# Attention by score and value matrices with the biases folded in, router weights spread by DMA through DRAM, and an unrolled loop with `down` one turn late

## The chip, the cores and the metric

One core of a Trainium2 chip. The metric is the device time in microseconds (us) of one execution; 180.87 is the median of three runs before (180.59 to 180.98).

## What is computed

Sixteen batch elements of 128 tokens with 128 features, and 120 context tokens each. Everything is fp32.

```python
xn = layernorm(x)
c2s = softmax((xn Wq_c + bq_c)(ctx Wk_s + bk_s)^T / sqrt(128)) (ctx Wv_s + bv_s)
s2c = softmax((ctx Wq_s + bq_s)(xn Wk_c + bk_c)^T / sqrt(128)) (xn Wv_c + bv_c)
s2c = interp_linear(s2c, 128)                     # from 120 to 128 rows
gate = sigmoid([c2s, s2c] Wg^T + bg)
x = x + gate * c2s + (1 - gate) * s2c
h = layernorm(x)
p = sigmoid(h gate_w + gate_b); values, experts = top_k(p, 2); values /= sum(values)
x = x + h + mlp(h, shared) + sum_k values_k * mlp(h, expert_k)   # 16 experts, 64 hidden each
```

## The kernel before, in words

The work is done in 8 groups of two batch elements, N = 256 tokens. Matmuls that matter for precision are made of three float32r matmuls on the high and low parts of both operands (`split3`); the others are fp32. For one group the attention makes four projections (`project`, 12 matmuls), scores, exps, values with the gate's weights multiplied in (`values`, 12 matmuls), the transposed probabilities (`probs_t`), and the mix (`mix`). Then a layernorm gives `h`, `transpose_h` its transpose, `logits` the router's scores. The experts are computed densely: chunk 0 of `gate_up` is the shared one, chunks 1 to 8 hold two experts each; ScalarE (ACT) applies silu, VectorE (DVE) multiplies into `mul`, GpSimd (POOL) multiplies by the token's router weight (`weigh`), and `down` adds nine chunks up in bank `Y`. The router weights come onto the rows by `spread`: TensorE (PE) multiplies a selection matrix by the transposed weights `wT`, and ACT copies the product from PSUM into `wbs`.

Each engine has its own program, written out by hand; semaphores order them. After a start that does group 0's attention and half of group 1's, a loop body `turn(g)` interleaves the experts of group f = g - 1 with the attention of group g and the projections of g + 1. It runs for g = 1 to 6 as a hardware loop, once more for g = 7 without a next group, and the last group's experts follow. In a turn, `down(f, c)` follows `gate_up(f, c)` within the same turn. The router of group g is worked out at the end of turn g, its weights are transposed in turn g + 1 after `gate_up(f, 3)`. On ACT, `ht_copy` and `ht_split` (the copies of the transposed h) and then `exps` of the next group end a turn; the next turn begins with `silu(f, 0)`. Exp and silu need different activation tables.

What the change and the steps below touch: `project` L843, `scores` L855, `values` L863, `probs_t` L872, `mix` L883, `transpose_h` L892, `logits` L900, `weights_t` L906, `gate_up` L822 to L824 (in `split3`), `spread` L931, `down` L944, and the PE order in `turn`; on ACT `exps` L363, `gate` L375, `ht_copy` L380, `silu` L389, `weights_rows` L398, `ffn_hi` L453; on DVE `ln1_apply` L512 (xn), `ln2_apply` L593 (h), `ht_rest` L599, `router_a` L614 and L620, `up_mul` L638, `finish` L646, `sigmoids` and `weights` L652 to L684; on POOL `ln2` L273, `mix` L282, `router` L293, `weigh` L304 and the low parts of the expert weights L328.

## Time and profile before

| | |
|---|---|
| median of three runs | 180.87 us (180.59 to 180.98) |
| span of the profiled execution, first to last instruction | 178.2 us |
| PE, DVE, ACT, POOL busy | 163.7, 132.8, 106.1, 82.9 us |
| transferred | 6.39 MB |

The profile has no time of its own for the profiled execution beside the span; the median is 2.67 us longer than that. Busy matmuls are pipelined, so PE's 92% is a share of time with a matmul under way, not of its peak. An fp32 matmul of 128 columns is two records, a float32r matmul or a transpose one.

### The profile page before, as it was taken

To read this page: it belongs to the slowest core of one execution; us is meant where nothing else is said; L and a number is where in the kernel's file an instruction comes from. 1 tells how busy PE (TensorE), PEld (TensorE's weight loads), DVE (VectorE), ACT (ScalarE), POOL (GpSimd) and SP (SyncE) were. 2 spreads that over 40 slices of the span, in tenths; PEclk is the share of its full clock that TensorE was granted. 3 is DMA by queue.
4 is the path that set the end of the run, shared out by engine and by line. 5 is a ranking of instruction groups with operands and counts; after the bars stand their busy time and mean duration, and the time that the engine had idled before them with its cause. 6 is when DMAs were issued, how large, how long until landed. Compare 5 with 4: busy or idle time off the path is not lost. (4 is left out here: it accounts for less than half of the span.)

```text
span 178.2 us, 4315 instructions
## 1 busy us (share of the span) xinstructions
PE 163.7 (92%) x1318; PEld 158.6 (89%) x1318; DVE 132.8 (75%) x464; ACT 106.1 (60%) x262; POOL 82.9 (47%) x123
## 2 busy tenths in 40 slices
PE   7796598799999999999999999999999999979994
PEld 7585498699899989998999989998999899979893
DVE  2599968986888678957896689766986789676622
ACT  3537145465685659555866577656954695643550
POOL 3226406375534654266435543556327642474380
PEclk9999879999999999999999999999999999999999
DMA  5998000001000000000000000000000001000100
GB/s 166 265 314 265 28 6 0 0 2 31 0 4 29 28 0 0 29 0 28 0 20 10 28 0 0 29 28 0 0 29 0 0 0 33 0 0 0 33 0 29
DMA packets 8880, 6.39 MB, mean 36 GB/s; under 512 B 744, under 2 KB 8232, under 8 KB 8872
## 3 DMA queue, kind: packets, MB, share of 16 engines
q1 hardware_dynamic: 8584, 5.89, 11.2%
q10 hardware_dynamic: 288, 0.39, 0.7%
q8 instruction: 4, 0.07, 0.1%
q14 instruction: 4, 0.03, 0.1%
HBM read 5.24 MB, written 1.05 MB: 35 GB/s over the span
## 5 line engine op out<-in xcount | busy, mean ns | idle before, releaser
L304 POOL TENSOR_TENSOR hid<-wbs,mul 128x256 f32<-128x256 f32 x56 | 40.1, 736 | 24.3 <-ACT wbs L398 15.3
L944 PE MATMUL Y<-wd,hid 128*128 128x128 f32 x288 | 41.3, 277 | 0.0
L389 ACT ACTIVATE sil<-GU 128x256 f32<-128x256 f32 (+1 forms) x72 | 26.8, 382 | 21.4 <-PE GU L824 20.5
L638 DVE TENSOR_TENSOR mul<-GU,sil 128x256 f32<-128x256 f32 x64 | 26.1, 420 | 16.0 <-ACT sil L389 16.0
L944 PEld LDWEIGHTS Y<-wd,hid 128*128 128x128 f32 x288 | 36.5, 191 | 0.1
L822 PE MATMUL GU<-hT_hi,wg_hi 128*128 128x256 f32 x64 | 19.7, 308 | 1.3 <-DVE hid L633 1.3
L398 ACT ACTIVATE wbs<-BV 128x512 f32<-128x512 f32 x29 | 17.3, 596 | 2.5 <-PE BV L931 2.4
L824 PE MATMUL GU<-hT_hi,wu_lo 128*128 128x256 f32 x64 | 18.0, 281 | 0.0
L822 PE MATMUL GU<-hT_hi,wu_hi 128*128 128x256 f32 x64 | 17.9, 280 | 0.0
L823 PE MATMUL GU<-hT_lo,wu_hi 128*128 128x256 f32 x64 | 17.9, 280 | 0.0
L823 PE MATMUL GU<-hT_lo,wg_hi 128*128 128x256 f32 x64 | 17.9, 280 | 0.0
L824 PE MATMUL GU<-hT_hi,wg_lo 128*128 128x256 f32 x64 | 17.9, 280 | 0.0
L288 POOL TENSOR_TENSOR x2h<-x,h 128x256 f32<-128x256 f32 x8 | 8.7, 1094 | 19.0 <-DVE yout L646 19.0
L293 POOL TENSOR_TENSOR ez<-inv_e,top 128x4 f32<-128x4 f32 x8 | 9.7, 1207 | 10.7 <-DVE top L620 10.7
L593 DVE TENSOR_SCALAR h<-x,mv,rs 128x128 f32<-128x128 f32 x16 | 10.7, 707 | 5.3 <-POOL rs L275 5.3
L931 PE MATMUL BV<-wT,sel 128*128 128x256 f32 x58 | 13.4, 313 | 0.0
L822 PEld LDWEIGHTS GU<-hT_hi,wg_hi 128*128 128x128 f32 x64 | 12.1, 189 | 1.5 <-DVE hid L633 1.5
L363 ACT ACTIVATE prob<-BQ,nmx 128x120 f32<-128x120 f32 (+1 forms) x32 | 11.2, 363 | 2.0 <-DVE nmx L539 2.0
L823 PEld LDWEIGHTS GU<-hT_lo,wg_hi 128*128 128x128 f32 x64 | 12.1, 190 | 0.0
L822 PEld LDWEIGHTS GU<-hT_hi,wu_hi 128*128 128x128 f32 x64 | 12.1, 189 | 0.0
L824 PEld LDWEIGHTS GU<-hT_hi,wu_lo 128*128 128x128 f32 x64 | 12.1, 189 | 0.0
L823 PEld LDWEIGHTS GU<-hT_lo,wu_hi 128*128 128x128 f32 x64 | 12.0, 188 | 0.0
(191 smaller groups left out, 453.2 us busy)
## 6 DMA issues: line engine op xcount, KB each, us to landing
out<-yout SPq DMA_DIRECT2D x8, 128.0 KB, 1.8
ctx_t<-ctx_in SPq DMA_DIRECT2D x8, 120.0 KB, 2.1
x_all<-x SPq DMA_DIRECT2D x1, 768.0 KB, 7.7
cst<-const_in SPq DMA_DIRECT2D x1, 520.0 KB, 7.2
wg<-wg_in SPq DMA_DIRECT2D x1, 512.0 KB, 6.6
wu<-wu_in SPq DMA_DIRECT2D x1, 512.0 KB, 6.6
wd<-wd_in SPq DMA_DIRECT2D x1, 512.0 KB, 7.9
aw<-attn_w SPq DMA_DIRECT2D x1, 384.0 KB, 4.6
```

The costliest lines, as they stand in the source:

```text
L293: nc.gpsimd.tensor_tensor(ez[:], inv_e[:], top[:, :, 0:2], ALU.pow).then_inc(s_ez, 1)
L304: nc.gpsimd.tensor_tensor(hid[:, c % RING, :], wbs[:, c - 1, :], mul[:, c % RING, :], ALU.mult).then_inc(s_hid, 1)
L363: nc.scalar.activation(prob[:, b, side, 0:k], BQ[:, (2 * b + side) * 128:(2 * b + side) * 128 + k], ACT.Exp, bias=nmx[:, b, side:side + 1] ...
L389: nc.scalar.activation(sil[0:p, c % GR, :], GU[c % GR][0:p, 0:N], ACT.Silu).then_inc(s_sil, 1)
L398: nc.scalar.activation(wbs[:, 2 * j:2 * j + 2, :].rearrange("p c n -> p (c n)"), SPREADB[j if last else 0][:], ACT.Copy).then_inc(s_wbs, 1)
L593: nc.vector.tensor_scalar(h[:, b, :], x2[:, b, :], mv2[:, b, 0:1], rs2[:, b:b + 1], ALU.subtract, ALU.mult).then_inc(s_h, 1)
L638: nc.vector.tensor_tensor(mul[:, c % RING, :], GU[c % GR][:, N:2 * N], sil[:, c % GR, :], ALU.mult)\
L822: mm(dst, w_hi, r_hi, start=True, stop=False)
L823: mm(dst, w_hi, r_lo, start=False, stop=False)
L824: return mm(dst, w_lo, r_hi, start=False, stop=True)
L931: prod = mm(SPREADB[j if last else 0][:, i * N:(i + 1) * N], sel[:, 2 * j + i, :], wT[:], start=True, stop=True)
L944: last = mm(Y[:, b * 128:(b + 1) * 128], src[:, b * 128:(b + 1) * 128], wd[:, c, :], start=(c == 0 and b == 0), stop=(c == NF - 1), skip_g ...
```

## The change

The scores are re-associated: `(xn Wq + bq)(ctx Wk + bk)^T` becomes `xT` times a projected context (`gk`), with matrices `at` worked out on the chip at the start and the biases folded in; what is constant along a softmax row is dropped. The values too: first the tokens are mixed by the probabilities (`mix_tokens`), then the value and gate matrices are applied (`mix`). The layernorm's mean is folded into the matrices, `xt` and `h` are made on ACT by an activation with a scale and a bias per row. `spread` and its copies on ACT are gone: `wT` is stored to a DRAM buffer `w_rows` and loaded back, 64 partitions at a time, into `wbs` (two transfers of 512 KB a group). Buffers of mul, hid0, h, hT and yout are doubled. All turns are unrolled, t = 0 to 7: turn t does `gate_up` of group t, `down` of group t - 1, the second half of the attention of t + 1 and the first half of t + 2. The router of group t now runs inside turn t. The core of the diff, PE first (the conditions that leave out what the first and last turns don't have are cut):

```diff
+            def project(g):
...
+                split3(BV[:, 0:N], at_hi[:, 0, :], at_lo[:, 0, :], c_hi[:], c_lo[:]).then_inc(s_g, 1)
+                split3(BK[:, N:2 * N], at_hi[:, 1, :], at_lo[:, 1, :], c_hi[:], c_lo[:]).then_inc(s_g, 1)
+            def mix_tokens(g):
...
+                for b in range(GB):
+                    mm(BT[:, b * 128:(b + 1) * 128], c_all[0:C, g * GB + b, :], pT[0:C, b, 0, :], start=True, stop=True)
+                for b in range(GB):
+                    last = mm(BT[:, N + b * 128:N + (b + 1) * 128], xt[:, g * GB + b, :], pT[:, b, 1, :], start=True, stop=True)
+                last.then_inc(s_z, 1)
             def mix(g, b):
...
-                mm(mix_bank(g, b)[:, 0:256], pT[0:C, b, 0, :], val[0:C, b, 0, :], start=True, stop=False, skip_group_check=True)
-                mm(mix_bank(g, b)[:, 128:256], pT[:, b, 1, :], val[:, b, 1, 128:256], start=False, stop=True,
-                   skip_group_check=True)
-                mm(mix_bank(g, b)[:, 256:384], pT[:, b, 1, :], val[:, b, 1, 0:128], start=False, stop=True,
-                   skip_group_check=True).then_inc(s_av, 1)
+                split3(MIXB[b][:, 0:256], z_hi[:, 0, at], z_lo[:, 0, at], wv_hi[:, 0, :], wv_lo[:, 0, :])
+                split3(MIXB[b][:, 128:384], z_hi[:, 1, at], z_lo[:, 1, at], wv_hi[:, 1, :], wv_lo[:, 1, :],
+                       first=False).then_inc(s_m, 1)
             def down(f, c):
                 if c == 0:
                     pe.wait_ge(s_mul, NF * f + 1)
-                    pe.wait_ge(s_y, f + 1)
+                    if 0 < f < NG - 1:
+                        pe.wait_ge(s_y, f)
...
+            for t in range(NG):
+                b, n, p = t + 1, t + 2, t - 1
+                gate_up(t, 0)
+                gate_up(t, 1)
...
+                    down(p, 0)
+                    probs_t(b)
+                gate_up(t, 2)
+                    transpose_ctx(n)
+                    transpose_x(n)
+                gate_up(t, 3)
+                weights_t(t)
+                    mix_tokens(b)
+                    down(p, 1)
+                gate_up(t, 4)
+                    project(n)
+                    down(p, 2)
+                    down(p, 3)
+                gate_up(t, 5)
+                    mix(b, 0)
+                    mix(b, 1)
+                    down(p, 4)
+                gate_up(t, 6)
+                    scores(n)
+                    down(p, 5)
+                gate_up(t, 7)
+                    down(p, 6)
+                gate_up(t, 8)
+                    transpose_h(b)
+                    down(p, 7)
+                    down(p, 8)
+                    logits(b)
+            for c in range(NF):
+                down(NG - 1, c)
 # SyncE
+            def weight_rows(g):
+                sp.wait_ge(s_wT, g + 1)
+                sp.dma_start(w_rows[g].rearrange("h (c n) -> (h c) n", c=CH), wT[:, g % 2, :]).then_inc(s_row, 16)
+                sp.wait_ge(s_row, 16 * (g + 1))
...
+                for half in range(2):
+                    sp.dma_start(wbs[64 * half:64 * half + 64, g % 2, :, :].rearrange("p c n -> p (c n)"),
+                                 w_rows[g, half].partition_broadcast(64)).then_inc(s_wb[g % 2], 16)
 # ACT, the end of turn t
+                silu(t, 6)
+                silu(t, 7)
+                    xt_apply(n + 1)
+                    h_apply(b)
+                silu(t, 8)
+                    ht_split(b)
+                    exps(n)
 # DVE, the begin of turn t
+                    finish(p - 1)
+                up_mul(t, 0)
+                router_top(t)
+                up_mul(t, 1)
+                router_index(t)
+                one_hot(t)
+                up_mul(t, 2)
+                sigmoids(t)
+                weights(t)
 # POOL, turn t
+                router(t)
+                    for c in range(1, CH + 1):
+                        weigh(p, c)
+                    mix_sum(b)
+                    ln2(b)
+                    residual(b)
+                    base(n)
 # the start: POOL
+            for n, (w, hi, lo) in enumerate(((wg, wg_hi, wg_lo), (wu, wu_hi, wu_lo))):
+                pool.wait_ge(s_hi, n + 2)
+                tt(lo[:], w[:], hi[:].bitcast(fp32), ALU.subtract).then_inc(s_lo, 1)
+            mix_sum(0)
 # the start: ACT
+            z_split(0)
+            ffn_hi(1)
+            gate(0, 0)
+            gate(0, 1)
+            ffn_hi(2)
+            exps(1)
+            h_apply(0)
+            xt_apply(2)
+            ht_split(0)
```

Three places of the new order, as the built programs have it. On ACT, the seam between two turns before (`hT_hi` is `ht_split`, `prob` are the exps, `sil` the first silus):

```order
L380 ACTIVATE hT<-BT 128x256 [waits h_transposed]
L387 REGISTER_ALU
L389 ACTIVATE sil<-GU 128x256 [waits gate_up_done]
L384 ACTIVATE hT_hi<-BT 128x256
L363 ACT_TABLE_LOAD
L363 ACTIVATE prob,rsum<-BQ,nmx 128x120 [waits neg_max]
L363 ACTIVATE prob,rsum<-BQ,nmx 128x128
```

and in the change:

```order
L406 ACTIVATE h<-x2,nb2,rs2 128x128 [waits shift2]
L406 ACTIVATE h<-x2,nb2,rs2 128x128
L423 ACTIVATE sil<-GU 128x256 [waits gate_up_done]
L411 ACTIVATE hT_hi<-BK 128x256 [waits h_transposed]
L412 ACTIVATE hT<-BK 128x256
L387 ACT_TABLE_LOAD
L387 ACTIVATE prob,rsum<-BQ,nmx 128x120 [waits neg_max]
L387 ACTIVATE prob,rsum<-BQ,nmx 128x128
L387 ACTIVATE prob,rsum<-BQ,nmx 128x120
L387 ACTIVATE prob,rsum<-BQ,nmx 128x128
L423 ACT_TABLE_LOAD
L423 ACTIVATE sil<-GU 64x256 [waits gate_up_done]
```

The two loads and the exps stand where they stood, but h itself and both copies of its transpose are now ahead of them. On DVE, the same seam in the change (`probn` is the normalising, `yout` is `finish`, `hid` the first product of the turn, `lg` and `top` the router):

```order
L563 TENSOR_TENSOR hT_lo<-BK,hT_hi 128x256 [waits hT_ready]
L531 RECIPROCAL rinv<-rsum 128x4 [waits exp_done]
L535 TENSOR_TENSOR probn<-prob,rinv 128x512 [waits probs_transposed,inv_sum]
L626 TENSOR_TENSOR yout<-Y,x2h 128x256 [waits x2h_ready,down_done]
L608 TENSOR_TENSOR hid<-GU,sil 64x256 [waits down_done,silu_done]
L567 TENSOR_TENSOR lg<-BT,brow 128x32 [waits router_logits]
L571 MAX top<-lg 128x8 [waits logits_biased]
```

Before, `lg` and `top` stood ahead of hT_lo, and `yout` between the router's last steps. On PE, the begin of turn 2 in the change (`Y<-wd,hid` is `down(1, 0)`, `BK<-cst,probn` is `probs_t`, `BV<-cst,wst` is `weights_t`), first up to the second wait:

```order
L733 MATMUL GU<-hT_hi,wu_lo 128x256
L857 MATMUL Y<-wd,hid 128x128 [waits y_ready,mul_done]
L857 MATMUL Y<-wd,hid 128x128
L782 MATMUL BK<-cst,probn 128x128 [waits hT_lo_ready,probs_normed]
L783 MATMUL BK<-cst,probn 128x128
```

and, after the two transposes of the next tokens and gate_up(2, 3), the third:

```order
L732 MATMUL GU<-hT_lo,wu_hi 128x256
L733 MATMUL GU<-hT_hi,wu_lo 128x256
L829 MATMUL BV<-cst,wst 32x128 [waits s2c_gated,weights_row]
L829 MATMUL BV<-cst,wst 32x128
L792 MATMUL BT<-pT,c_all 128x128 [waits logits_biased,pT_ready]
```

`down(1, 0)` waits for `y_ready`, which `yout` above gives; probs_t has moved from after `gate_up(f, 3)` to after `gate_up(t, 1)`; `weights_t` now waits for weights of the turn's own group.

## Rows read from the trace of the kernel before

**Rows 1.** The page, part 1: busy us, share of the span, instructions.

```profile
PE 163.7 (92%) x1318; PEld 158.6 (89%) x1318; DVE 132.8 (75%) x464; ACT 106.1 (60%) x262; POOL 82.9 (47%) x123
```

**Rows 2.** Stages: length; PE, PEld, DVE, ACT, POOL busy us (x records); clock; DMA.

```profile
0.00:30.30 30.30, 23.29 (x152) 21.38 (x153) 22.70 (x75) 13.27 (x33) 10.57 (x21) 0.94 0.52 153
89.30:108.44 19.14, 18.81 (x161) 18.49 (x159) 14.93 (x53) 12.96 (x33) 9.29 (x14) 1.00 0.04 13
163.27:178.20 14.93, 11.94 (x100) 11.36 (x98) 6.48 (x22) 5.80 (x14) 6.29 (x10) 1.00 0.06 19
```

**Rows 3.** Waits of PE: engine line, for whom, us in total, times, longest.

```profile
PE BT L892 <- DVE h L593: 3.2, 7, 1.1
```

**Rows 4.** The chain that ended last, then PE's timeline: start us, us, what.

```profile
169.16 0.12 PE GU L822
...
171.02 0.44 PE Y L944 x4
...
114.00 0.68 PE L883 MATMUL BT<-val,pT 120*128 120x256 f32 x2
...
114.88 0.49 PE L931 MATMUL BV<-wT,sel 128*128 128x256 f32 x2
```

**Rows 5.** ACT's timeline at the end of a turn.

```profile
105.56 1.28 ACT L363 ACT_TABLE_LOAD   x1
...
108.37 1.28 ACT L389 ACT_TABLE_LOAD   x1
109.66 0.65 ACT L389 ACTIVATE sil<-GU 64x256 f32<-64x256 f32 x2
```

**Rows 6.** The chain that ended last, router; then DVE's timeline in a middle turn.

```profile
161.51 0.43 DVE mul L638
...
162.53 1.12 POOL ez L293
...
163.96 0.19 DVE sg L657
...
109.02 0.17 DVE L657 RECIPROCAL sg<-ez 128x4 f32<-128x4 f32 x1
...
109.94 0.23 DVE L672 TENSOR_TENSOR ohw<-oh,wt 128x64 f32<-128x64 f32 x1
```

**Rows 7.** Timelines of ACT, POOL, DVE, PE: from the tanh to hT_lo.

```profile
117.44 0.28 ACT L375 ACTIVATE gt<-BV 128x128 f32<-128x128 f32 x1 [0.94 <-PE BV L886]
...
118.60 0.74 POOL L282 TENSOR_TENSOR x<-s2c,xc 128x256 f32<-128x256 f32 x1 [1.03 <-DVE s2c L565]
...
107.40 0.42 DVE L599 TENSOR_TENSOR hT_lo<-BT,hT_hi 128x256 fp32r<-128x256 f32 x1
...
121.37 1.44 DVE L593 TENSOR_SCALAR h<-x,mv,rs 128x128 f32<-128x128 f32 x2 [0.70 <-POOL rs L275]
...
159.91 0.44 PE L892 MATMUL BT<-cst,h 128*128 128x128 f32 x2 [1.06 <-DVE h L593]
...
160.39 0.38 ACT L380 ACTIVATE hT<-BT 128x256 f32<-128x256 f32 x1 [0.90 <-PE BT L892]
```

**Rows 8.** Start: POOL, DVE, PE; then the page's granted clock in 40 slices.

```profile
15.12 2.35 POOL L328 TENSOR_TENSOR wg_lo<-wg,wg_hi 128x1024 fp32r<-128x1024 f32 x1 [2.63 <-ACT wg_hi L453]
...
15.55 4.30 DVE L512 TENSOR_SCALAR xn<-x_all,mv,rs 128x128 f32<-128x128 f32 x2
...
19.91 0.44 PE L835 MATMUL BQ<-cst,xn 128*128 128x128 f32 x2 [3.71 <-DVE xn L512]
...
PEclk9999879999999999999999999999999999999999
```

**Rows 9.** The page: GB/s in 40 slices; DMA issues, KB each, us to landing.

```profile
GB/s 166 265 314 265 28 6 0 0 2 31 0 4 29 28 0 0 29 0 28 0 20 10 28 0 0 29 28 0 0 29 0 0 0 33 0 0 0 33 0 29
...
out<-yout SPq DMA_DIRECT2D x8, 128.0 KB, 1.8
...
wg<-wg_in SPq DMA_DIRECT2D x1, 512.0 KB, 6.6
```

More of the change, by code:

```diff
@@ L443, in _ @@
[L443 to L447 removed]
+                fn(sil[0:p, c % GR, :], GU[c % GR][0:p, 0:N], ACT.Silu).then_inc(s_sil, 1)
             def ffn_hi(n):
@@ new lines, in weights @@
+            def weights(g):
+                dve.wait_ge(s_sgr, g + 1)
+                tt(wt[:], sg[:], sgr[:].unsqueeze(2).broadcast_to([128, GB, 2]), ALU.mult).then_inc(s_wt, 1)
+                dve.wait_ge(s_wt, g + 1)
+                tt(ohw[:], oh[:], wt[:].unsqueeze(3).broadcast_to([128, GB, 2, E]), ALU.mult).then_inc(s_ohw, 1)
+                dve.wait_ge(s_ohw, g + 1)
+                if g > 0:
+                    dve.wait_ge(s_wtt, g)
+                tt(wst[:, :, 0:E], ohw[:, :, 0, :], ohw[:, :, 1, :], ALU.add).then_inc(s_ws, 1)
@@ L796, in _ @@
-            ln1_stats(6, 7)
-            values(1, 0)
-            dve.wait_ge(s_cst2, 16)
-            sigmoids(0)
-            weights(0)
-            up_mul(0, 0)
-            weights_sum(0)
-            weights_rest(0)
-            normalise(1)
-            ln1_stats(7, NG)
-            with dve.Fori(1, NG - 1) as g:
-                turn(g)
-            turn(NG - 1, front=False)
-            f = NG - 1
-            for c in range(1, NF):
-                up_mul(f, c)
-            weigh_last(f)
@@ L814, in _ @@
-            finish(f)
+            normalise(1)
+            ln1_stats(3, 5)
+            ht_rest(0)
+            for t in range(NG):
+                b, n, p = t + 1, t + 2, t - 1
+                if p >= 1:
+                    finish(p - 1)
[7 more added lines that the diff above has]
+                weights(t)
+                if n < NG:
+                    ctx_rest(n)
+                up_mul(t, 3)
+                if b < NG:
+                    z_rest(b)
+                up_mul(t, 4)
+                if n < NG:
+                    keys(n)
+                up_mul(t, 5)
+                if b < NG:
+                    mix(b, 0)
+                    mix(b, 1)
+                up_mul(t, 6)
+                if b < NG:
+                    ln2_stats(b)
+                if n < NG:
+                    row_max(n)
+                if t == 0:
+                    ln1_stats(5, NG)
+                up_mul(t, 7)
+                if t == NG - 1:
+                    for c in range(2, CH, 2):
+                        weigh_last(c)
+                up_mul(t, 8)
+                if b < NG:
+                    ht_rest(b)
+                if n < NG:
+                    normalise(n)
@@ L816, in _ @@
+            weigh_last(CH)
+            finish(NG - 2)
+            finish(NG - 1)
         @block.tensor
@@ new lines, in _ @@
+            pe.wait_ge(s_pad, 3)
+            transpose_ctx(0)
+            pe.wait_ge(s_wo, 3)
+            for n in range(2):
+                mm(GU[2][:, n * 128:(n + 1) * 128], wo[:, 2 + n, :], wo[:, n, :], start=True, stop=True)
+            pe.wait_ge(s_bcol, 16)
+            for n in range(2):
+                last = mm(GU[2][:, 256 + n:257 + n], wo[:, n, :], bcol[:, 2 + n:3 + n], start=True, stop=True)
+            last.then_inc(s_at, 1)
+            transpose_x(0)
+            pe.wait_ge(s_ath, 1)
@@ L1028, in _ @@
-            probs_t(0)
-            keep_warm(BRIDGES[1])
-            transpose_in(1)
+            pe.wait_ge(s_wvr, 1)
+            pe.wait_ge(s_wvh, 2)
+            mm(GU[1][:, 0:256], meanm[:], wv[:, 1, :], start=True, stop=True).then_inc(s_wvm, 1)
+            transpose_ctx(1)
+            transpose_x(1)
+            project(1)
+            probs_t(0)
+            mix_tokens(0)
+            scores(1)
+            pe.wait_ge(s_wvs, 2)
             mix(0, 0)
             mix(0, 1)
-            pe.wait_ge(s_qkw, 2)
```

1038 lines of the change are left out of this document (448 added, 590 removed).

## Prediction

> **What bounds the kernel now.** I read the page first: TensorE (PE) is busy 92% of the span [rows 1]. An average can hide a stage, so next the busy times by stage, for the start, one middle turn and the end [rows 2]: the middle turn lasts 19.14 us, holds 161 PE records and has PE busy for 18.81; the granted clock is 1.00. The list of waits agrees: inside the loop PE waits only for h, 3.2 us over seven turns [rows 3]. So seven of the eight groups run at PE's own pace. The pace, from the chain that ended last: a float32r matmul of 256 columns takes 0.12 us, a `down` (two matmuls, four records) 0.44, so 0.11 to 0.12 a record [rows 4]. The sum is made against the profiled execution's span, 178.2 us; the median of the runs, 180.87, is 2.67 longer, and I carry that difference over. It splits into a start of 30.3 us up to the first gate_up, 133.0 us of turns, and 14.9 us from the last group's first gate_up on [rows 2].
>
> **What the change takes from PE.** By the order of the instructions a full turn loses six of its twelve projection matmuls, the twelve of `values`, eight spreads, and the fp32 mix: 0.88 us for one batch element [rows 4], 1.76 for two. It gains twelve float32r matmuls in the new mix and eight fp32 records in mix_tokens. In time: 0.72 + 1.44 + 0.96 + 1.76 - 1.44 - 0.90 = 2.5 us less, or 139 records instead of 161. At 0.117 us a record a full turn would be 16.3 us, if PE were never kept waiting. The whole verdict hangs on that "if", because the new order puts four waits into PE's queue in one turn.
>
> **The new turn, followed from its first gate_up at T.** PE may begin when hT_lo is written. Just ahead of that, ACT has done its two copies of h (hT ends at T - 0.5) and then stands in this order: a table load, four exps, a table load back, and only then silu(t,0). In the trace that stretch is 1.28 + 1.52 + 1.28, from the first load to the silu [rows 5]. So silu(t,0) starts at T + 3.6. In the old loop the same silu starts 1.2 us after its turn does, at 108.44 [rows 2, 5], since hT_lo didn't end the turn there.
> First consequence: VectorE (DVE) normalises behind the exps (T + 3.2), then runs finish, and `down(t-1,0)` waits for finish. PE reaches that wait at T + 1.06 and gets through at T + 3.7.
> Second: the router now stands behind up_mul(t,0). From that multiply to ez takes 1.02 us and from ez to sg 1.43 [rows 6], so the first sigmoid starts at T + 4.0 + 2.5 = T + 6.5. Four small steps to ohw take 0.92 with another operation in between, 0.85 without [rows 6]; with ohw, the sum and the hand-over to PE, `weights_t` can start at T + 7.85. PE gets there at about T + 6.8 and stands another 1.1 us.
> From there PE works without a gap: weights_t 0.22, mix_tokens 0.88, a down 0.42, gate_up 0.75, project 0.72, two downs 0.85, gate_up 0.75, mix 1.42, in all 6.0 us, to T + 13.9. The other operands are ready: POOL's products of the previous group start after its router work at T + 6.5 and take 0.74 each, so the first is done at 7.3 and PE wants it at 9.0.
> Third, the tail of the attention: from tanh to mix_sum 1.16 us, from mix_sum to h 2.77 [rows 7], with 0.24 before the tanh. New are two 128x1 operations on POOL (nothing like them in the trace; at least 0.2 each like the smallest POOL sum, at most the 0.71 of the pow; I take 0.45 for both, since they are a plain product) and h on ACT instead of DVE. An activation of 128 columns with two pointer operands isn't in the trace either: the tanh takes 0.28 and an exp 0.36, so two take 0.55 to 0.75; I take 0.65. Then transpose to copy 0.48, the copies 0.67, hT_lo 0.42 and hand-overs [rows 7]: 7.0 us in all. PE's own work up to transpose_h ends at T + 18.3, so it waits 0.95 us there and 0.5 us more for hT and hT_lo.
> **A full turn is 7.85 + 6.0 + 7.0 = 20.85 us against 19.14.** PE does some 15.8 us of work in it. The saving is real, and the waits take twice what it gives: 2.6, 1.1, 0.95 and 0.5 us. The chain doesn't depend on how much PE work there is at the turn's beginning.
>
> **The whole sum.** Turn 0 starts with the exps and the normalising already done: silu at T + 0.8, weights_t at T + 5.05, then 4.75 of PE (no downs) and 7.0: 16.8. Turns 1 to 5: 5 x 20.85 = 104.25. Turn 6 has no project: 20.1. Turn 7 has no table load, so weights_t comes at T + 4.9; then the expert weights leave through DRAM. wT is copied by T + 5.8, the 16 KB store lands 1.9 later (a 128 KB store takes 1.8 [rows 9]), and 1 MB comes back. No transfer like it is in the trace: at the 314 GB/s of the fullest slice it takes 3.3 us and more for the way, and two loads like wg, which landed after 6.6 us in a full queue, would take 13 one after the other [rows 9]. Nothing else is on the queues then, so I take 4.9, near the rate. hid starts at T + 12.7, POOL's four products take 2.9, the last downs and the last store 3.8: 19.4 against 14.9. Before that last group this way is hidden: it has a turn's time.
> The start is the term I know least. The two xn operations that took 4.3 us together on DVE, while POOL was busy, go, since xt is now made on ACT; PE had waited 3.7 us for them [rows 8]. But wg_hi and wu_hi now stand behind z_split and a tanh on ACT, and POOL makes wg_lo and wu_lo (2.35 us each [rows 8]) before mix_sum(0). Working the queues through, exps(0) end at about 14. Behind them ACT makes xt(1), two weight halves and c_hi, project(1) can begin at 16.7, keys end at 17.8, pT at 19.0, mix_tokens at 19.9, z_hi at 20.9, wg_hi at 21.9, wu_hi (behind the tanhs) at 24.7, wu_lo at 27.1, x2 at 27.9. The rest of the tail and one more xt on ACT ahead of hT take 4.8: T is 32.7; 30 to 36 are its bounds. After the twelve warm-up matmuls PE idles for some 5 us. In the start of the old kernel a 3.7 us wait was followed by slices with 0.8 and 0.7 of the granted clock [rows 8], so I add 1.2 us to turn 0 for matmuls at the lower of the two levels, 1.2 instead of 2.4 GHz.
> 32.7 + 16.8 + 1.2 + 104.25 + 20.1 + 19.4 = 194.5 of span, 16.3 more than before; the time is 180.87 + 16.3, or **197 us**.
> The Trainium skill, "ScalarE: Activation LUTs", section "What ACT_TABLE_LOAD costs", adds a drain of about 1.4 us to every switch of table. By it each of turns 1 to 5 would be 2.8 us longer, 14 us in all; the trace has the first exp 0.01 us behind its load, so the trace decides and nothing is added.
>
> **Rivals.**
> *PE's pace decides after all.* If silu, router and h came early enough, the turns would be 12.1 (103 records), 5 x 16.3 and 14.2, and with the old start and my end the span is 157.5, the time 160. For it: PE is the bound now and loses 14% of its records. Against it: the weights would have to be there at T + 4.1, and the row of loads and exps alone ends at 3.6, with 4.2 us of router behind it. It decides only if ACT's order differs from the one shown. 13%.
> *The same chain, shorter.* If the unseen operations cost their lower bounds (0.25 and 0.1 us), the hand-overs are tighter and the start is still 30.3, seven turns are some 0.7 us shorter each: 197 - 2.4 - 4.9 = 190, and with 1.6 us less for the broadcast and 1.2 less for the clock, 187. 11% for 183 to 190.
> *The clock falls in every turn.* PE now stands for 2.6 us near each turn's beginning. Gaps of 1.1 us left the clock at 1.00, 3.7 us did not; between them the trace shows nothing. If it fell, the 26 records up to weights_t at twice their time would arrive 1.8 us late, in turns 2 to 6: 197 + 9 = 206. 14%. The Trainium skill, "TensorE: Matmul & The Clock Gate", section "A second HAM failure mode: psum-queue depth-cycling", says that short, frequent idling between groups of matmuls made one kernel's clock swing between its levels; that speaks for this rival, and no row here shows it.
> *Nothing changes*, the saving and the waits cancelling: the turn would have to be 18.7 us with my start and end. 2%.
>
> **How the numbers follow.** My case, 190 to 203 us, has 60%; it is wide by the start (3 us either way) and the broadcast. With the shorter chain below and most of the clock case above, 183 to 208 holds some 82%. About 0.2% is what a measurement of this kernel can tell from no change; faster by more has 13%, no change 2%, slower 85%.
>
> **What would show it.** Right: turns some 21 us apart with PE at three quarters; waits of PE at the first `down` or probs_t for DVE, at weights_t for wst, at transpose_h for h; a silu(t,0) behind two table loads and four exps; ez of turn t a good 5 us after T; a hole of several us on PE before the last downs, ended by hid. Wrong: turns near 16 us with PE full, a first gate_up before 28 us, or PE's waits in the loop adding up to under 2 us a turn.

## The result and the profile after

The changed kernel takes 225.81 us (median of 4 runs, 225.33 to 226.84), the kernel before, on the same chip, 180.93 (180.59 to 181.09): a ratio of 1.250, 95% interval 1.245 to 1.254. It is slower, as forecast, but by 44.9 us and not by 16, and outside the range of 183 to 208. Where the executions of one kernel below lie more than 1.5% apart, its time is that of the faster ones. The profiled execution spans 224.3 us against 178.2. From the page of the changed kernel, TensorE's row and the granted clock in 40 slices:

```profile
PE 169.2 (75%) x1184; PEld 161.7 (72%) x1184; DVE 115.7 (52%) x398; ACT 103.5 (46%) x271; POOL 95.0 (42%) x167
...
PEclk9995595899599988999769999997999887967699
```

TensorE's share fell from 92% [rows 1] to three quarters, as predicted. That its busy time rose from 163.7 to 169.2 us, with fewer records, is the first hint: before, the clock showed one dent [rows 8]; now it dips all along the span. The busy times by stage of the changed kernel (start; turns 0 to 6, each from its first gate_up to the next; last stage), to be laid beside [rows 2]; the column behind POOL's is the granted clock, ahead of DMA share and GB/s:

```profile
0.00:38.46 38.46, 25.31 (x140) 23.39 (x141) 18.67 (x64) 16.67 (x47) 15.55 (x35) 0.82 0.51 123
38.46:56.85 18.39, 14.60 (x105) 13.71 (x105) 11.79 (x52) 10.13 (x25) 6.99 (x14) 0.87 0.26 59
56.85:78.82 21.97, 18.83 (x140) 18.32 (x141) 12.33 (x42) 12.32 (x34) 11.61 (x21) 0.89 0.21 50
78.82:102.55 23.73, 18.29 (x142) 17.65 (x141) 12.59 (x43) 12.70 (x34) 10.24 (x17) 0.93 0.24 51
102.55:128.21 25.66, 19.61 (x140) 18.91 (x141) 13.20 (x43) 12.69 (x34) 10.23 (x17) 0.87 0.21 48
128.21:150.55 22.34, 16.97 (x141) 16.13 (x141) 12.72 (x43) 12.81 (x34) 10.25 (x17) 1.00 0.24 55
150.55:174.28 23.73, 18.26 (x142) 17.61 (x141) 12.62 (x43) 11.93 (x32) 10.26 (x17) 0.93 0.23 51
174.28:199.22 24.94, 18.22 (x122) 17.54 (x123) 11.37 (x39) 10.39 (x28) 9.56 (x16) 0.85 0.21 49
199.22:224.27 25.05, 19.08 (x126) 18.39 (x126) 10.44 (x29) 3.82 (x10) 10.28 (x14) 0.81 0.25 59
```

The 46.1 us of span were lost in the start (38.46 - 30.3 = 8.2), in turns 0 to 6 (160.8 - 133.0 = 27.8) and in the last stage (25.05 - 14.9 = 10.1). Turns 2 to 5 hold the same instructions and last 22.34 to 25.66 us, longest where the clock is lowest. Turn 4, at 1.00, is the one to read the chain from.

What TensorE waited for, in the list of waits of the changed kernel (total, times, longest):

```profile
PE BV L829 <- DVE wst L601: 16.6, 8, 2.7
PE BK L815 <- ACT h L406: 14.5, 8, 5.4
PE Y L857 <- DVE yout L626: 11.8, 5, 2.4
...
PE BQ L857 <- POOL hid L325: 0.9, 1, 0.9
```

The first three are weights_t, transpose_h and the first `down`: the waits that the forecast named. Inside the loop TensorE had only the wait for h before, 3.2 us in all [rows 3]; now it has all three. The last line is the hole ahead of the last downs: it was forecast as several us, and is 0.9. Turn 4 by engine, timeline of the changed kernel. ScalarE at the turn's beginning (T = 128.21):

```profile
127.67 1.28 ACT L387 ACT_TABLE_LOAD   x1
128.97 0.36 ACT L387 ACTIVATE prob<-BQ,nmx 128x120 f32<-128x120 f32 x1
...
130.48 1.28 ACT L423 ACT_TABLE_LOAD   x1
131.77 0.65 ACT L423 ACTIVATE sil<-GU 64x256 f32<-64x256 f32 x2
```

The pattern of [rows 5] now stands inside the turn: silu(t,0) at T + 3.56. TensorE's three waits:

```profile
131.88 0.68 PE L857 MATMUL Y<-wd,hid 128*128 128x128 f32 x4 [2.36 <-DVE yout L626]
...
137.32 0.39 PE L829 MATMUL BV<-cst,wst 128*32 128x128 f32 x2 [1.97 <-DVE wst L601]
...
148.86 0.44 PE L815 MATMUL BK<-cst,h 128*128 128x128 f32 x2 [0.98 <-ACT h L406]
```

The first and third are near the forecast (2.36 for 2.6, 0.98 for 0.95); weights_t comes at T + 9.11, not at T + 7.85. VectorE shows why, in the row of small operations behind the sigmoid:

```profile
134.74 0.17 DVE L587 RECIPROCAL sg<-ez 128x4 f32<-128x4 f32 x1
134.94 0.25 DVE L589 TENSOR_TENSOR sgs<-sg 128x2 f32<-128x2 f32 x1
135.23 0.17 DVE L591 RECIPROCAL sgr<-sgs 128x2 f32<-128x2 f32 x1
135.43 0.45 DVE L595 TENSOR_TENSOR wt<-sg,sgr 128x4 f32<-128x4 f32 x1
135.91 0.71 DVE L597 TENSOR_TENSOR ohw<-oh,wt 128x64 f32<-128x64 f32 x1
136.65 0.61 DVE L601 TENSOR_TENSOR wst<-ohw 128x32 f32<-128x32 f32 x1
```

and GpSimd beside it, in the same turn:

```profile
134.44 2.10 POOL L318 TENSOR_TENSOR hid<-wbs,mul 128x256 f32<-128x256 f32 x3
```

sg starts at T + 6.53, as forecast. But ohw takes 0.71 where the same operation took 0.23 before, at 109.94 [rows 6]. GpSimd then stood idle, as its next operation shows (idle for 2.73 us ahead of it):

```profile
111.36 1.22 POOL L288 TENSOR_TENSOR x2h<-x,h 128x256 f32<-128x256 f32 x1 [2.73 <-DVE yout L646]
```

In the changed kernel its products run one after the other, and by the trace those of this stretch end at 135.18, 135.86, 136.54 and 137.22. sgs ends at 135.19, wt at 135.88, ohw at 136.62, wst at 137.27: each of the four operations ends as a product ends, 0.02 to 0.08 us behind it.

### The profile page after: what moved, and what is told of

It is laid out like the page before. It is cut to its first block, busy times and chain, and to the rows that moved or that the text cites. A ratio compares the mean times of both kernels' runs of the same rounds, so it can differ in the third digit from the quotient of the medians.

```text
span 224.3 us, 3574 instructions
## 1 busy us (share of the span) xinstructions
PE 169.2 (75%) x1184; PEld 161.7 (72%) x1184; DVE 115.7 (52%) x398; ACT 103.5 (46%) x271; POOL 95.0 (42%) x167
## 3 DMA queue, kind: packets, MB, share of 16 engines
HBM read 13.10 MB, written 1.18 MB: 64 GB/s over the span
## 4 chain that ended last, share of the span: by engine, by line
PE 48%; ACT 18%; DVE 12%; issue 10%; POOL 10%; POOLq 0%; DVEq 0%; ACTq 0%
PE Y L857 8%; PE GU L731 4%; ACT prob L387 4%; PE GU L732 4%; PE GU L733 4%; ACT h L406 3%; ACT L387 3%; POOL hid L318 2%; PE BT L792 2%; PE GU L737 2%; PE BT L794 2%; ACT sil L423 2%; DVE ohw L597 2%; PE BK L783 2%; DVE wst L601 2%
## 5 line engine op out<-in xcount | busy, mean ns | idle before, releaser
L731 PE MATMUL GU<-hT_hi,wg_hi 128*128 128x256 f32 x64 | 24.4, 381 | 0.0
L300 POOL TENSOR_TENSOR x<-s2c,xc 128x256 f32<-128x256 f32 x8 | 5.8, 728 | 42.9 <-DVE xc L551 42.9
L308 POOL TENSOR_TENSOR ez<-inv_e,top 128x4 f32<-128x4 f32 x8 | 8.1, 1017 | 35.9 <-DVE top L571 35.9
L732 PE MATMUL GU<-hT_lo,wg_hi 128*128 128x256 f32 x64 | 19.5, 304 | 0.0
L733 PE MATMUL GU<-hT_hi,wg_lo 128*128 128x256 f32 x64 | 19.4, 304 | 0.0
L731 PE MATMUL GU<-hT_hi,wu_hi 128*128 128x256 f32 x64 | 19.4, 303 | 0.0
L829 PE MATMUL BV<-cst,wst 128*32 128x128 f32 x16 | 3.6, 311 | 16.6 <-DVE wst L601 16.6
L815 PE MATMUL BK<-cst,h 128*128 128x128 f32 x16 | 3.8, 323 | 14.5 <-ACT h L406 14.5
L732 PEld LDWEIGHTS GU<-hT_lo,wg_hi 128*128 128x128 f32 x64 | 13.9, 218 | 0.0
L731 PEld LDWEIGHTS GU<-hT_hi,wg_hi 128*128 128x128 f32 x64 | 13.9, 218 | 0.0
L541 DVE TENSOR_TENSOR z_lo<-BT,z_hi 128x512 fp32r<-128x512 f32 x8 | 5.5, 691 | 16.0 <-ACT z_hi L397 16.0
L733 PEld LDWEIGHTS GU<-hT_hi,wg_lo 128*128 128x128 f32 x64 | 13.7, 213 | 0.0
```

The costliest lines, as they stand in the source:

```text
L300: tt(x2[:, g % 2, :, :], s2c[:], xc[:], ALU.add).then_inc(s_x2, 1)
L308: tt(ez[:], inv_e[:], top[:, :, 0:2], ALU.pow).then_inc(s_ez, 1)
L541: tt(flat(z_lo[:]), BT[:], flat(z_hi[:]).bitcast(fp32), ALU.subtract).then_inc(s_zlo, 1)
L731: mm(dst, w_hi, r_hi, start=first, stop=False, skip_group_check=True)
L732: mm(dst, w_hi, r_lo, start=False, stop=False, skip_group_check=True)
L733: return mm(dst, w_lo, r_hi, start=False, stop=True, skip_group_check=True)
```

## The experiments

**1. Does the clock cost time, or only the chain?** Dummy matmuls fill TensorE's waits in the loop:

```diff
+            def fill(k, muls, n):
+                pe.wait_ge(s_mul, muls)
+                for _ in range(n):
+                    mm(GU[k][:, 0:128], warm_up[:], warm_up[:], start=True, stop=True)
...
+                if 1 <= p < NG - 2:
+                    fill(2, NF * t, 9)
                 if p >= 0:
                     down(p, 0)
...
+                if t > 0:
+                    fill(1, NF * t + 2, 8)
                 weights_t(t)
...
+                    fill(0, NF * t + 7, 9 if t == 0 else 4)
                     transpose_h(b)
```

> The changed kernel, with dummy fp32 matmuls of 128 columns put into TensorE's queue ahead of its three waits of a turn: 9 ahead of the down that waits for finish (turns 2 to 6), 8 ahead of weights_t (turns 1 to 7), 3 or 4 ahead of transpose_h (9 in turn 0). They write free banks, and at some 0.22 us each they end about when the wait does, so they take no wait away. Theory A (the granted clock falls because TensorE stands): the stretches at half clock go out of the loop, turns 1 to 6 come to the 22.3 us that turn 4 took at clock 1.00, and the last stage to some 22.5: 225.8 - 6 (turns 2, 3, 5) - 3 (turn 6) - 3 (turn 7 and what is left in turn 1) = about 213 us. Theory B (only the chain of waits counts, the clock hurts nothing on it): 225 to 227 us.

Measured: 216.2 us. A turn of it, busy times by stage:

```profile
100.80:123.17 22.37, 21.64 (x182) 20.86 (x183) 12.76 (x43) 12.81 (x34) 10.29 (x17) 1.00 0.23 55
```

Turns 1 to 5 all come to 22.36 to 22.39 us. No dependence was taken away, only idleness, and 9.6 us went: that is theory A, a little under its 12 to 13. (1.2 of the 9.6 are the start, which this edit doesn't touch and which differs by that much between runs; and the last stage stayed at 24.85 us, where 22.5 was forecast.) In the changed kernel the link can be seen by stretches of 3 us from the end of the first wait of a turn, here of turn 2 and turn 4:

```profile
82.48:85.48 3.00, 3.00 (x14) 3.00 (x15) 1.72 (x10) 1.03 (x3) 1.60 (x3) 0.50 0.16 46
131.88:134.88 3.00, 2.94 (x24) 2.75 (x25) 2.20 (x12) 1.94 (x6) 1.61 (x3) 1.00 0.15 44
```

Both follow an idle time of 2.36 us that began at clock 1.00. In one TensorE had the lower level, 1.2 GHz, and got 14 records in; in the other 2.4 GHz and 24. So such a wait does not always bring the clock down; of the turns with it, only turn 4 escaped.

**2. GpSimd's products beside the router.** They now begin behind wst:

```diff
                 router(t)
                 if t > 0:
+                    pool.wait_ge(s_ws, t + 1)
                     for c in range(1, CH + 1):
                         weigh(p, c)
```

> The changed kernel, but GpSimd begins its eight hid products of a turn only after VectorE has written wst of that turn. In the profile wt, ohw and wst take 0.45, 0.71 and 0.61 us while those products run. Theory A (the last steps of the router are slow because GpSimd works at the same time): they fall to some 0.2 to 0.3 us each, weights_t comes about 1.2 us earlier in each of turns 1 to 7, 225.8 - 8 = about 217.5 us, give or take 3 by where the clock falls. Theory B (they are that long by themselves, or weights_t waits for something else): no change in weights_t, 225 to 227 us.

Measured: 212.4 us, 13.4 less. VectorE's same operations in turn 3 of it:

```profile
108.54 0.16 DVE L596 TENSOR_TENSOR wt<-sg,sgr 128x4 f32<-128x4 f32 x1
108.73 0.22 DVE L598 TENSOR_TENSOR ohw<-oh,wt 128x64 f32<-128x64 f32 x1
108.99 0.19 DVE L602 TENSOR_TENSOR wst<-ohw 128x32 f32<-128x32 f32 x1
```

1.77 us of work became 0.57: theory A. Nothing but the moment at which GpSimd begins was changed, so the pull is shown. The gain is larger than its 8 us: turns 2 to 5 gave 6.9 us together, at much the same clock (0.92), and the last stage, 25.05 us before, came to 22.17 with the clock at 0.96 instead of 0.81.

**3. Both together.** The edits of 1 and 2, with 3 dummies instead of 8 ahead of weights_t.

> The changed kernel with both earlier edits: GpSimd's products begin after wst, and dummy matmuls fill TensorE's waits in the loop (9, 3 and 4 of them; 9 ahead of the first transpose_h). Theory A (the forecast's chain was right and it missed only GpSimd's pull on wt, ohw and wst and the clock): turns 2 to 5 come to the forecast's 20.85 us, within 0.5, at clock 1.00; time 225.8 - 9.6 - 1.2 x 7 = about 207 us. Theory B (the two overlap, the clock's loss being part of what the earlier wst gave back): turns of 21.5 us or more, 210 us or more.

Measured: 204.95 us. Turn 3 and the last stage:

```profile
97.68:118.75 21.07, 20.55 (x174) 19.77 (x173) 11.44 (x43) 12.81 (x34) 10.32 (x17) 1.00 0.26 59
...
181.22:202.96 21.74, 15.94 (x133) 15.08 (x132) 9.18 (x30) 3.81 (x10) 10.32 (x14) 1.00 0.28 68
```

The forecast's turn of 20.85 is there: turns 2 to 5 last 21.04 to 21.07 us (theory A). And not by errors that cancel: in turn 3 (T = 97.68) weights_t starts at T + 7.83, forecast 7.85, and the next turn 13.24 us later, forecast 13.0:

```profile
105.51 0.39 PE L835 MATMUL BV<-cst,wst 128*32 128x128 f32 x2
```

Its chain was right; what it missed in the loop are these two things.

**4. What holds the chain: the exps, or the router's place?** First, the table loads away (a tanh takes the place of the exponential in groups 1 to 7):

```diff
-                           ACT.Exp, bias=nmx[:, b, side:side + 1], scale=SCALE,
+                           (ACT.Exp if g == 0 else ACT.Tanh), bias=nmx[:, b, side:side + 1], scale=SCALE,
```

> The changed kernel with the exponential of groups 1 to 7 replaced by a tanh, which is in the table that silu uses; the four operations stay, the two table loads of 1.28 us go. It leaves out the exponential of the softmax. Theory A (the two loads and the four exps ahead of silu(t,0) set the turn): silu(t,0), the first down and weights_t come 2.56 us earlier in turns 1 to 6, the first wait nearly goes: 225.8 - 15 = about 210 us, and less if the clock then falls seldomer. Theory B (TensorE's own work or the tail of the attention sets the turn, so that the row on ScalarE is hidden): under 4 us gained, 222 us or more.

Measured: 215.6 us, between the two theories. The turns at clock 1.00 last 21.18, 1.16 less, not 2.56, and VectorE shows what is late next:

```profile
107.86 0.42 DVE L612 TENSOR_TENSOR mul<-GU,sil 128x256 f32<-128x256 f32 x1 [0.81 <-ACT sil L423]
108.20 0.17 DVE L587 RECIPROCAL sg<-ez 128x4 f32<-128x4 f32 x1
```

The sigmoid stands behind up_mul(t,2), whose gate_up stands behind the first `down` and probs_t on TensorE. Then the opposite, VectorE's order alone:

```diff
                     finish(p - 1)
-                up_mul(t, 0)
                 router_top(t)
-                up_mul(t, 1)
                 router_index(t)
                 one_hot(t)
-                up_mul(t, 2)
                 sigmoids(t)
                 weights(t)
+                if 0 < t < NG - 1:
+                    normalise(b)
+                up_mul(t, 0)
+                up_mul(t, 1)
+                up_mul(t, 2)
...
                     ht_rest(b)
-                if n < NG:
-                    normalise(n)
```

with GpSimd behind wst, as in 2.

> The changed kernel, with VectorE's order alone changed: finish and the whole router stand first in its turn, normalise and the up_muls behind them, and GpSimd's products begin after wst; ScalarE and TensorE keep their order. Theory A (the row of table loads and exps on ScalarE sets the turn by itself, through probs_t and gate_up(t,2)): turns of 20.5 us or more at clock 1.00, no gain over e2_pool_after_wst, 208 us or more. Theory B (the router's place behind up_mul(t,0) sets it): turns of some 19 us, 200 us or less.

Measured: 213.1 us, no gain over 2. TensorE's wait moved by one step, to probs_t, which needs the exps and then VectorE's normalising:

```profile
108.62 0.48 PE L783 MATMUL BK<-cst,probn 128*128 128x128 f32 x1 [2.95 <-DVE probn L536]
```

But this edit doesn't single out the row on ScalarE. VectorE's normalising, and GpSimd's products, which now begin behind wst:

```profile
107.34 1.23 DVE L536 TENSOR_TENSOR probn<-prob,rinv 128x512 f32<-128x512 f32 x1
...
107.30 5.30 POOL L318 TENSOR_TENSOR hid<-wbs,mul 128x256 f32<-128x256 f32 x7 [1.37 <-DVE wst L602]
```

The exps end at 106.16, but the normalising stands behind the router and starts 1.18 us later, and beside the products it takes 1.23 us instead of 0.69. So about half of the wait of 2.95 us is VectorE's new order and the same pull on another operation; what the exps alone hold in this order isn't shown.

Next the row was moved, with the scores ahead of the mix on TensorE, GpSimd behind wst, and VectorE's start of the turn as in the changed kernel. Other operations move with it: the first `down` stands behind mix_tokens and no longer ahead of probs_t, transpose_h stands ahead of the last gate_up, and the row maxima and the normalising follow the new places of scores and exps. TensorE's queue, then ScalarE's, cut:

```diff
                 gate_up(t, 4)
+                if n < NG:
+                    scores(n)
+                if p >= 0:
+                    down(p, 1)
+                if b < NG:
+                    mix(b, 0)
+                    mix(b, 1)
                 gate_up(t, 5)
...
                 silu(t, 4)
...
                     gate(b, 0)
                     gate(b, 1)
+                if n < NG:
+                    exps(n)
                 silu(t, 5)
+                if b < NG:
+                    h_apply(b)
                 silu(t, 6)
+                if b < NG:
+                    ht_split(b)
                 silu(t, 7)
-                if b < NG:
-                    h_apply(b)
                 silu(t, 8)
-                if b < NG:
-                    ht_split(b)
-                if n < NG:
-                    exps(n)
```

> As e5_loop_order, but VectorE keeps its old order at the start of the turn (up_mul(t,0), router_top, up_mul(t,1), one_hot, up_mul(t,2), sigmoids). Theory A (moving the exps and the scores is what gained): 184.8 plus 1 to 1.5 us in each of seven turns for weights_t behind up_mul(t,2), 190 to 196 us. Theory B (the router's place was half of it): 202 us or more.

Measured: 192.2 us, turns of 18.43 at clock 1.00: theory A. With GpSimd behind wst and the clock held, but in the old order, the turn was 21.05 (experiment 3), so these moves together give 2.6 us a turn; what part is the exps' alone isn't separated. And with the router first as well, on VectorE:

```diff
+                router_top(t)
                 up_mul(t, 0)
-                router_top(t)
-                up_mul(t, 1)
                 router_index(t)
                 one_hot(t)
-                up_mul(t, 2)
+                up_mul(t, 1)
                 sigmoids(t)
                 weights(t)
+                up_mul(t, 2)
```

> The changed kernel with another order in the loop, nothing left out: finish and the router's first steps stand first in VectorE's turn; scores come ahead of the mix on TensorE; the four exps with their table loads stand behind the two tanhs, where ScalarE waits for mix_sum and ln2; down(t-1,0) follows mix_tokens; GpSimd's products begin after wst. Theory A (the forecast's chain: exps ahead of silu(t,0), router behind it): the waits at the first down and at weights_t go, a turn is 16.8 to 18.5 us at clock 1.00, so 225.8 - 5 x 5 (turns 1 to 5) - 5 (turn 6) = about 196 us. Theory B (the turn is set by something that the order doesn't touch, such as the tail from mix to h or the single buffers): turns of 21 us or more and 212 us or more.

Measured: 184.8 us, 41 less than the changed kernel and 11 under theory A's 196. A turn of it by stage, and where its table loads stand now on ScalarE:

```profile
94.17:111.76 17.59, 16.66 (x141) 16.10 (x141) 11.79 (x44) 12.51 (x33) 10.41 (x17) 1.00 0.31 69
```

```profile
104.65 1.28 ACT L388 ACT_TABLE_LOAD   x1
...
107.46 1.28 ACT L424 ACT_TABLE_LOAD   x1
```

The loads cost what they did, but in the time in which ScalarE waits for mix_sum and ln2. TensorE is busy for 16.7 of 17.6 us: the turn of 16.3 that the forecast worked out for a TensorE that never waits is nearly reached, with the same instructions.

**5. The start.** mix_sum(0) and ln2(0) ahead of wu_lo on GpSimd:

```diff
             for n, (w, hi, lo) in enumerate(((wg, wg_hi, wg_lo), (wu, wu_hi, wu_lo))):
+                if n == 1:
+                    mix_sum(0)
+                    ln2(0)
                 pool.wait_ge(s_hi, n + 2)
...
-            mix_sum(0)
-            ln2(0)
```

> The changed kernel, with mix_sum(0) and ln2(0) moved ahead of wu_lo on GpSimd in the start. In the profile x2(0) begins at 31.66 us, when wu_lo ends, though its operands are there at 29.05. Theory A (wg_lo and wu_lo on GpSimd hold the start): x2(0) begins at 29.1, the first gate_up at some 36 instead of 38.5, time about 223.3 us. Theory B (the start is set by TensorE at half clock, or wu_lo is then late for gate_up(0,1)): the first gate_up within 0.5 us of 38.5, time 225 to 227 us.

Measured: x2(0) at 29.56 instead of 31.66, first gate_up at 36.38, time 224.6 us: the 2 us are there in the start, but turn 1 gave most back (24.17 us at clock 0.81). Then order and dummies together:

```diff
             transpose_ctx(1)
+            keep_warm(WARM_A)
             transpose_x(1)
-            project(1)
             probs_t(0)
+            project(1)
             mix_tokens(0)
-            scores(1)
+            keep_warm(WARM_B)
             pe.wait_ge(s_wvs, 2)
             mix(0, 0)
             mix(0, 1)
-            keep_warm(12)
+            scores(1)
+            keep_warm(WARM_C)
```

with 10, 5 and 16 dummies, and with ScalarE's and VectorE's queues in the same order.

> The changed kernel with another order in the start, nothing left out: probs_t(0) and mix_tokens(0) no longer stand behind the second group's scores, wg_hi is made while ScalarE waits for the first row maxima, wu_hi ahead of the tanhs, exps(1) behind them, and dummy matmuls stand ahead of transpose_x(1), the mix and transpose_h(0). Theory A (the start lost its 8 us to the order of queues and to half clock): the first gate_up at 29 to 32 us instead of 38.5, time 217 to 220 us. Theory B (the weights' loads or the longer row of weight products set it): the first gate_up at 35 us or later, 222 us or more.

Measured: first gate_up at 30.46, 217.45 us: theory A. To tell the two apart, the dummies alone and the order alone:

> The changed kernel, with dummy matmuls alone in TensorE's waits of the start: 11 ahead of transpose_x(1), 4 ahead of project(1), 2 ahead of mix_tokens(0), 3 ahead of the mix, and 32 instead of 12 ahead of transpose_h(0). Theory A (the start lost its 6 us over the forecast to half clock): clock 1.00 in it, the work from project(1) to the mix, 9.5 us at half clock, some 4 us shorter, and the first gate_up at 34 to 35 us, time some 4 us less, 222 us. Theory B (the order of the queues): the first gate_up at 37 us or later, 224 us or more.

> As e7_start_order without its new dummy matmuls ahead of transpose_x(1) and the mix, and with the 12 of the changed kernel ahead of transpose_h(0). If the order alone gave the 8 us: the first gate_up at 30.5 to 31.5 us. If the clock gave half of it: at 33 us or later.

Measured: 222.5 and 220.9 us. The start with dummies alone:

```profile
0.00:34.71 34.71, 28.93 (x221) 27.33 (x221) 20.80 (x64) 16.20 (x47) 16.10 (x35) 1.00 0.57 137
```

and with the order alone:

```profile
0.00:31.94 31.94, 21.90 (x141) 20.21 (x141) 19.38 (x64) 17.01 (x47) 16.16 (x35) 0.91 0.59 149
```

The dummies alone are theory A; the order alone falls between its two cases. From 38.46 the clock takes off 3.75 us, the order 6.5, both 8.0: they overlap. (Without an edit to the start its first gate_up lay between 36.95 and 38.46 in the profiled runs.)

**6. The end.** SyncE and GpSimd in the last stage of the changed kernel; the page has 5.7 us to landing for each broadcast:

```profile
208.02 0.31 SPq L212 DMA_DIRECT2D w_rows<-wT  x1
209.43 1.09 SPq L217 DMA_DIRECT2D wbs<-w_rows  x2
```

```profile
216.63 3.58 POOL L325 TENSOR_TENSOR hid<-wbs,mul 128x256 f32<-128x256 f32 x4 [8.18 <-DMA wbs<-w_rows]
```

The 16 KB are back in 1.4 us (forecast 1.9), but the first products start 7.2 us after the broadcasts are issued, not 4.9. First attempt, the weights spread by matmuls, with VectorE multiplying all eight chunks from PSUM:

```diff
+                for c in range(c0, c1):
+                    if c == 7:
+                        pe.wait_ge(s_lastd, 2)
+                    at = slice((c - 1) % 2 * N, ((c - 1) % 2 + 1) * N)
+                    mm(SPREADB[(c - 1) // 2][:, at], pick[:, c - 1, :], wT[:, (NG - 1) % 2, :], start=True, stop=True).then_inc(s_spread, 1)
```

> The changed kernel, but the last group's expert weights don't go through DRAM: eight fp32 matmuls with a 16 x 128 pattern of ones, made from the identity, spread wT over the rows, and VectorE multiplies from PSUM. Theory A (in the last stage the way through DRAM, from the store of wT at 208.0 to the products at 216.6, stands open): the stage falls from 25.05 to some 20 us, time about 221 us. Theory B (the stage is set by TensorE at half clock and its 1.0 us more work for the spreads, the way through DRAM being covered by gate_up and the downs): the stage stays at 24 us or more, 224.5 us or more.

Measured: 228.5 us, a miss, and worse than its theory B. The last stage:

```profile
197.88:226.36 28.48, 23.43 (x142) 21.27 (x142) 10.67 (x33) 3.82 (x10) 6.71 (x10) 0.84 0.05 15
```

TensorE went from 19.08 to 23.43 us busy, at 0.84 of its clock: the eight spreads are paid there, with 4.4 us. And the way through DRAM did have other work beside it: in the changed kernel TensorE waited only 0.9 us for the products behind it. Then both orders together, and on top of that the last broadcast in two halves, with VectorE's products and the residual sum of group 6 behind its last up_mul:

> The changed kernel with the new order of the loop and that of the start together, nothing left out. If the two losses are separate terms: first gate_up at 30.5 us, turn 0 at clock 1.00 some 16.5, five turns of 17.57, turn 6 15.8, last stage 20.7, together 171.4 of span, time about 174 us, 7 us below the kernel before. If they overlap (the loop took back what the start lost, or the clock falls at another place): 177 us or more.

```diff
+                    for part in range(2):
+                        ch = slice(part * CH // 2, (part + 1) * CH // 2)
+                        for half in range(2):
+                            sp.dma_start(wbs[64 * half:64 * half + 64, g % 2, ch, :].rearrange("p c n -> p (c n)"),
+                                         w_rows[g, half, ch.start * N:ch.stop * N].partition_broadcast(64)).then_inc(s_wbl[part], 16)
```

> As e10_both_orders, and the last group's weights come back from DRAM in two halves of four chunks each, with products and downs of the first half beside the second transfer, and the residual sum of group 6 between them. Theory A (the end stands open for the transfer, 5.4 us to landing, and the products behind it): the last downs start some 2.5 us earlier and the time is 1.5 to 2.5 us under that of e10_both_orders. Theory B (smaller transfers land no earlier, or the last products set the end): within 0.5 us of it.

Measured: 177.0 us for the orders (ratio to the kernel before 0.980, 0.975 to 0.985): not separate terms, which would have given 174. In the profile of the kernel with the split, turns 0 and 1 run at clock 0.85 and 0.91 and last 19.40 and 19.06 us, where 16.5 and 17.57 were forecast. With the split the time is 175.4 us, ratio 0.970 (0.965 to 0.974): 1.6 less, theory A, and faster than the kernel before. GpSimd's last four products of it come in two pairs, and the last stage is down from 20.66 us with the loop order alone to 19.09:

```profile
166.73 1.41 POOL L334 TENSOR_TENSOR hid<-wbs,mul 128x256 f32<-128x256 f32 x2 [1.69 <-DMA wbs<-w_rows]
168.59 1.63 POOL L334 TENSOR_TENSOR hid<-wbs,mul 128x256 f32<-128x256 f32 x2 [0.44 <-DMA wbs<-w_rows]
```

Last, dummies ahead of transpose_h in turn 0 of that kernel:

```diff
+                if t == 0:
+                    for _ in range(14):
+                        mm(Y[:, 0:128], warm_up[:], warm_up[:], start=True, stop=True)
                 if b < NG:
                     transpose_h(b)
```

> As e11_split_broadcast, with 14 dummy matmuls into the bank Y, which is free in turn 0, ahead of that turn's transpose_h, where TensorE stands for 3.48 us. Theory A (that wait brings the half clock of the end of turn 0 and of turn 1, 19.06 instead of 17.56): turn 1 at 17.6 us, time 1.5 to 2 us under that of e11_split_broadcast. Theory B (the half clock there has another cause, in the start): within 0.7 us of it.

Measured: 175.1 us (ratio 0.968, 0.963 to 0.974), theory B: turn 1 is at clock 1.00 but still 18.65 us long, now with 0.92 us of wait for wst, and turn 0 keeps 0.91. What brings the clock down there is left open.

## Why the prediction was wrong

Its sum beside the spans of the changed kernel and of experiment 3:

| stage | forecast | changed kernel | dummies, products behind wst |
|---|---|---|---|
| start | 32.7 | 38.46 | 36.95 |
| turn 0, with 1.2 for the clock | 18.0 | 18.39 | 18.83 |
| turn 1 | 20.85 | 21.97 | 20.86 |
| turns 2 to 5 | 83.4 | 95.46 | 84.24 |
| turn 6 | 20.1 | 24.94 | 20.34 |
| last stage | 19.4 | 25.05 | 21.74 |
| span | 194.5 | 224.27 | 202.96 |

- **Direction and mechanism: right.** The waits stand where they were forecast, and at clock 1.00 most of their sizes agree: silu(t,0) at T + 3.56 (3.6), the first `down` at T + 3.67 (3.7), sg at T + 6.53 (6.5), from weights_t to the next turn 22.34 - 9.11 = 13.2 us (6.0 + 7.0). With the two missed terms taken out, experiment 3 has the forecast's turn. That the exps' row is what sets it is shown in part: without its two table loads the turn is 1.16 us shorter, and the new order, in which it stands elsewhere, gives 2.6, together with other moves.
- **"weights_t can start at T + 7.85": failed, by 1.26 us a turn.** The steps behind sg were priced by [rows 6], where GpSimd had no products running, although the next lines let the products start at T + 6.5, just beside them. Experiments 1 and 3 differ by 8.1 us in turns 1 to 6 (133.5 against 125.4). The Trainium skill, "SBUF — State Buffer", section "Who interferes with whom", says that a VectorE instruction with two inputs in SBUF contends with a GpSimd instruction that reads SBUF, and that the ports they share are an exclusive lock. The trace agrees: the operations of two inputs end with the products, while the reciprocals between them stay at 0.17 us.
- **"The clock falls in every turn", 14% and not in the sum: failed.** All turns but turn 4 lost clock. The price was about right where it fell once (+1.4 us, forecast +1.8), too low where it fell further (+3.3 in turn 3). Dummies in the waits gave 9.6 us back (experiment 1), or 7.4 once GpSimd's products stood behind wst (experiments 2 and 3), near the 9 of this rival; its 206 left out the other failed steps. The forecast had the bounds (gaps of 1.1 us harmless, 3.7 us not) and sat a gap of 2.6 us, repeated in each turn, on the harmless side. The Trainium skill, "TensorE: Matmul & The Clock Gate", section "A second HAM failure mode: psum-queue depth-cycling", cited for this rival, describes a clock that swings between its two levels when the engine idles shortly and often. The trace agrees: in turn 2 the granted clock is 0.50 from 82.48 to 85.48 and 1.00 from 90 to 102.
- **"T is 32.7; 30 to 36 are its bounds": failed, 38.46.** exps(0) ended at 15.4 and not at 14, and project(1) began 1.4 us late. Then, after waits of 2.73 and 1.44 us, the work from project(1) to the mix ran at the lower level, and the forecast had put its 1.2 us for that on turn 0:

```profile
18.13:27.50 9.37, 8.68 (x38) 8.33 (x39) 3.47 (x7) 2.89 (x5) 2.05 (x1) 0.50 0.24 66
```

By the end of wu_hi the delay was 4.6 us, and from x2(0) on the rest took 6.1 us instead of 4.8. With the clock held the start is 34.71, within the bounds.
- **"I take 4.9" for the broadcast: failed, 7.2.** In experiment 3 the last stage is 2.3 us over the forecast. The broadcast is 2.3 over, the store 0.5 under, and the four products take 3.56 us instead of 2.9. In the changed kernel the store starts at T + 8.80 instead of the T + 5.52 of experiment 3, by the clock (0.81) and the late weights_t; that is the other 3.3 us. The forecast's "hole of several us" ahead of the last downs was only 0.9, so this sign of being right did not come.
- **The table's drain, weighed against the trace, and left out: right.** The first load starts as the copy of h ends (127.28 + 0.38, 127.67), and the first exp 0.02 us after the load ends (127.67 + 1.28, 128.97).

So 29.8 us of span were missing. Taken in the order of experiments 1 and 3, 9.85 went with the dummies (1.2 of them the spread of the start between runs), 11.46 with GpSimd's pull and what it brought with it, and 8.46 remain in experiment 3, half of them in the start. In the other order, experiment 2 first, the pull gives 12.6 and the dummies 8.7. Neither term alone explains the miss, and the pull is the larger in both. Why exps(0) came late in the start is left open.

## What to carry to other kernels

Where a chain of small operations is priced, look at what the other engines do in that very moment, not only at the row of the operation: a free engine's new work can triple it. A wait of TensorE costs more than its length, because the work behind it may run at half clock; put a range on that, or fill the wait. And a re-association that saves work pays only when the order of the queues follows it: the same instructions took 225.8 us in one order and 175.4 in another, with the last broadcast cut in two and some dummies more in the start.

## What the hardware showed that was not expected

- Equal waits had unequal effects on the clock. Idle times of 2.36 us and of 2.0 to 2.7 us in each turn left turn 4 at 1.00, turns 2 and 5 at 0.93 and turn 3 at 0.87; with mix_sum(0) moved in the start, turns 2 to 5 were all at 0.93 and all 23.89 us long. With the spreads of experiment 6, which leave the start and turns 0 to 5 as they were, turns 2 to 5 were all at 0.93 too, 23.05 to 23.97 us. So which turns lose clock can change where nothing in them was edited, and a gain of 2 us in one stage could vanish in the next.
- A 64-entry product on VectorE took 0.71 us instead of 0.22 beside GpSimd's products, but an up_mul that reads PSUM kept its 0.42 us beside them. Nor were two inputs needed: in the start nmx, of one input and four columns, took 1.53 us beside GpSimd's wg_lo (25.45 to 27.82) and ended at 27.85, just behind it; at 13.68, with GpSimd idle, the same operation took 0.17. Experiments 1 to 3 show the same, with 1.53 to 1.55:

```profile
26.31 1.53 DVE L527 TENSOR_SCALAR nmx<-mx 128x4 f32<-128x4 f32 x1
```

- Putting GpSimd's products later moved the pull and didn't end it: in experiment 4 the normalising, beside them, took 1.23 us instead of 0.69.
